# Projections and values of three attention layers as three fp32r products of split parts

## The diff under test

The inputs and weights of the query, key and value products are split into a high part of fp32r's 12 bits and a low rest, and each fp32 product becomes three fp32r products: high by high, high by low, low by high. The normalized input is turned three steps earlier, copied once as fp32 (into the memory of the normalized tile), once rounded as `xh` on ScalarE, and GpSimd subtracts to `xl`. The weights of both kinds of layer are loaded raw; at the end of the first expert layer VectorE combines the causal ones, ScalarE and VectorE split all of them, and they are stored in DRAM. Each attention layer loads its split weights from there. The projected tile now has four places, in the memory of `lo`. Cut to its core:

```diff
+        w_dram = nc.dram_tensor("w_dram", [2, 2, P, KC, 3, C], F32).ap()
...
-        wcau = sb("wcau", [P, KC, 3, C])
...
+        wraw = early_sb("wraw", [P, 2, KC, 3, C])
+        colscale = early_sb("colscale", [P, 2 * H])
+        usev = early_sb("usev", [P, 2 * H])
+        tail = xnT[:, 0, 0:2 * 64]
...
-                dve.wait_ge(loaded_cau, 32)
...
+        def combine_causal(dve, dst_all):
+
+            s_std, s_rec = colscale[:, 0:H], colscale[:, H:2 * H]
+            use, keep = usev[:, 0:H], usev[:, H:2 * H]
+            dve.tensor_scalar(use, use, 0.1, None, ALU.is_gt)
+            dve.drain()
...
+                        dst = columns(dst_all[:, k, n, c * P:(c + 1) * P])
...
+                wcomb = hots[:, 0:1024].rearrange("p (k a n) -> p k a n", k=KC, a=2)
+                whi = hots[:, 1024:4096].rearrange("p (m k a n) -> p m k a n", m=2, k=KC, a=3)
...
+                        combine_causal(dve, wcomb)
+                        dve.drain().then_inc(combined, 1)
+                        dve.wait_ge(whi_ready, 1)
+                        dve.tensor_tensor(wraw[:, 0, :, 0:2, :], wcomb, whi[:, 0, :, 0:2, :], ALU.subtract)
+                        dve.tensor_tensor(wraw[:, 0, :, 2, :], wraw[:, 0, :, 2, :], whi[:, 0, :, 2, :], ALU.subtract)
+                        dve.tensor_tensor(wraw[:, 1, :, :, :], wraw[:, 1, :, :, :], whi[:, 1, :, :, :],
+                                          ALU.subtract).then_inc(wlo_ready, 1)
...
+                        act.wait_ge(combined, 1)
+                        act.activation(whi[:, 0, :, 0:2, :].bitcast(F32R), wcomb, ACT.Copy)
+                        act.activation(whi[:, 0, :, 2, :].bitcast(F32R), wraw[:, 0, :, 2, :], ACT.Copy)
+                        act.activation(whi[:, 1, :, :, :].bitcast(F32R), wraw[:, 1, :, :, :], ACT.Copy).then_inc(whi_ready, 1)
...
+                        sp.wait_ge(wlo_ready, 1)
+                        for kind in range(2):
+                            sp.dma_start(w_dram[kind, 0], whi[:, kind, :, :, :]).then_inc(w_stored, 16)
+                            sp.dma_start(w_dram[kind, 1], wraw[:, kind, :, :, :]).then_inc(w_stored, 16)
+                        sp.wait_ge(w_stored, 64)
...
-            STEPS_ALL = range(-29, STEPS * NB + 26)
+            STEPS_ALL = range(-32, STEPS * NB + 26)
...
+                proj = lo[:, :, :].bitcast(F32)
...
-                xnT2 = own("xnT2", [P, 2, KC, T])
-                proj = own("proj", [P, 2, T])
+                xh = own("xh", [P, 2, KC, T], F32R)
+                xl = own("xl", [P, 2, KC, T], F32R)
+                xt = xn[:, :, :].rearrange("p t c -> p (t c)").rearrange("p (k t) -> p k t", k=KC)
+                wqk = own("wqk", [P, 2, KC, 2, C], F32R)
+                wv = own("wv", [P, 2, KC, C], F32R)
...
+                            b = batch_at(step, -27 + k)
+                            if b is not None:
+
+                                if k == 0:
+                                    pool.wait_ge(xh_ready, b + 1)
+                                pool.tensor_tensor(xl[:, b % 2, k, :], xt[:, k, :], xh[:, b % 2, k, :].bitcast(F32),
+                                                   ALU.subtract).then_inc(xl_ready, 1)
...
+                    def weights(first_batch):
+
+                        kind = 0 if causal(first_batch) else 1
+                        for part in range(2):
+                            sp.dma_start(wqk[:, part, :, :, :].bitcast(F32),
+                                         w_dram[kind, part, :, :, 0:2, :]).then_inc(wqk_loaded, 16)
+
+                    def value_weights(first_batch):
+
+                        kind = 0 if causal(first_batch) else 1
+                        for part in range(2):
+                            sp.dma_start(wv[:, part, :, :].bitcast(F32),
+                                         w_dram[kind, part, :, :, 2, :]).then_inc(wv_loaded, 16)
+
+                    weights(0)
+                    value_weights(0)
                     for step in STEPS_ALL:
+                        b = batch_at(step, -16)
+                        if b is not None and b % NBATCH == NBATCH - 1 and b + 1 < NB:
+
+                            sp.wait_ge(p_psum, 2 * KC * (b + 1))
+                            weights(b + 1)
+                        b = batch_at(step, 5)
+                        if b is not None and b % NBATCH == NBATCH - 1 and b + 1 < NB:
+
+                            sp.wait_ge(v_psum, 2 * (b + 1))
+                            value_weights(b + 1)
...
-                            act.activation(xnT2[:, b % 2, :, :], pb[:, bank:bank + 2, :], ACT.Copy).then_inc(xnT_ready, 1)
+                            act.activation(xt, pb[:, bank:bank + 2, :], ACT.Copy).then_inc(xt_ready, 1)
+                            act.wait_ge(xt_ready, b + 1)
+                            act.activation(xh[:, b % 2, :, :], xt, ACT.Copy).then_inc(xh_ready, 1)
...
-                            w = wcau if causal(b) else wfull
+                            if part == 0 and half == 0 and b % NBATCH == 0:
+                                pe.wait_ge(wv_loaded, 32 * (b // NBATCH + 1))
                             t = 2 * half + part
                             for k in range(KC):
-                                last = pe.matmul(pb[:, 7, part * C:(part + 1) * C], xnT2[:, b % 2, k, t * P:(t + 1) * P],
-                                                 w[:, k, 2, :], start=(k == 0), stop=(k == KC - 1))
+                                for n, (x, w) in enumerate(((xh, 0), (xh, 1), (xl, 0))):
+                                    last = pe.matmul(pb[:, 7, part * C:(part + 1) * C], x[:, b % 2, k, t * P:(t + 1) * P],
+                                                     wv[:, w, k, :], start=(k + n == 0), stop=(k == KC - 1 and n == 2))
...
+                            for n, (w, x) in enumerate(((0, xh), (0, xl), (1, xh))):
+                                last = pe.matmul(pb[:, 7, :], wqk[:, w, k, is_k, c * P:(c + 1) * P], x[:, b % 2, k, :],
+                                                 start=(k + n == 0), stop=(k == KC - 1 and n == 2))
...
-                        b = batch_at(step, -29)
+                        b = batch_at(step, -32)
                         if b is not None:
                             dve.drain()
                             for t in range(TPB):
                                 dve.bn_stats(stats[:, t, :], x_sb[:, b % NBATCH * TPB + t, :])
-                        b = batch_at(step, -28)
+                        b = batch_at(step, -31)
```

More of the change, by code:

```diff
@@ L66, in macaron_kernel @@
         ident = sb("ident", [P, P])
-        wfull = sb("wfull", [P, KC, 3, C])
         wfull_out = sb("wfull_out", [P, NG // 2, C])
-        wcau = sb("wcau", [P, KC, 3, C])
         wcau_out = sb("wcau_out", [P, NG // 2, C])
@@ L150, in prepare @@
         def prepare(sem, load, block_ctx):
-            carve = carver()
             wq_f = wq[:, :]
[L155 to L158, removed]
             loaded_x = sem("loaded_x")
             loaded_ffn = sem("loaded_ffn")
-            loaded_scales, loaded_cau = sem("loaded_scales"), sem("loaded_cau")
+            loaded_scales = sem("loaded_scales")
             loaded_router = sem("loaded_router")
@@ L178, in _ @@
             def _(act):
[L180 to L183, removed]
                 act.dma_start(router[:, :, :], ffn_router).then_inc(loaded_router, 16)
-                for dst, src in ((wcau[:, :, 2, :], cau_wv), (wcau_out[:, :, :], cau_wo), (wdec[:, :, :], dec_wqkv),
-                                 (wdec_out[:, :, :], dec_wout), (scale_b[:, :], ffn_scale), (wfull[:, :, 0, :], full_wq),
-                                 (wfull[:, :, 1, :], full_wk), (wfull[:, :, 2, :], full_wv),
+                act.dma_start(colscale[:, :], cau_std).then_inc(loaded_scales, 16)
+                act.dma_start(usev[:, :], cau_rec).then_inc(loaded_scales, 16)
+                for dst, src in ((wraw[:, 0, :, 0, :], cau_wq), (wraw[:, 0, :, 1, :], cau_wk), (wraw[:, 0, :, 2, :], cau_wv),
+                                 (wcau_out[:, :, :], cau_wo), (wdec[:, :, :], dec_wqkv),
+                                 (wdec_out[:, :, :], dec_wout), (scale_b[:, :], ffn_scale), (wraw[:, 1, :, 0, :], full_wq),
+                                 (wraw[:, 1, :, 1, :], full_wk), (wraw[:, 1, :, 2, :], full_wv),
                                  (wfull_out[:, :, :], full_wo), (bias_qk[:, 0, :], full_bq),
@@ L199, in _ @@
                 pool.drain()
-                pool.tensor_tensor(colscale, colscale, powers[:, 32:64], ALU.pow).then_inc(scales_ready, 1)
+                pool.tensor_tensor(colscale[:, :], colscale[:, :], powers[:, 32:64], ALU.pow).then_inc(scales_ready, 1)
                 pool.memset(ident[:, :], 0.0).then_inc(consts_zero, 1)
@@ L214, in _ @@
                 dve.tensor_scalar(wq_f, wq_f, 12582912.0, None, ALU.subtract)
-                dve.drain()
-                dve.wait_ge(loaded_cau, 32)
-                s_std, s_rec = colscale[:, 0:H], colscale[:, H:2 * H]
```

(87 more changed lines are left out.)

## The computation

```python
def _L1_ffn_ref(x, Wa, Wp, w_std, w_rec):          # causal layer
    Wb = Wa * col_scale[None, :]
    fused = x @ Wb
    ...
    Q_std = heads(fused[..., :q_std_end], Ds)
    K_std = heads(fused[..., q_std_end:k_std_end], Ds)
    V = heads(fused[..., k_std_end:v_end], D)
    Q_low = heads(fused[..., v_end:q_low_end], r)
    K_low = heads(fused[..., q_low_end:], r)
    use_ra = (w_rec > THRESHOLD)[None, :, None, None]
    q_tail = jnp.where(use_ra, K_low, Q_low)
    k_tail = jnp.where(use_ra, Q_low, K_low)
    Qf = jnp.concatenate([Q_std, q_tail], axis=-1)
    Kf = jnp.concatenate([K_std, k_tail], axis=-1)
    scores = jnp.einsum('bhtd,bhsd->bhts', Qf, Kf) * scale
    scores = jnp.where(causal[None, None], scores, jnp.finfo(scores.dtype).min)
    attn = jax.nn.softmax(scores, axis=-1)
    out = jnp.einsum('bhts,bhsd->bhtd', attn, V)
    return out.transpose(0, 2, 1, 3).reshape(Bx, Tx, C) @ Wp
def _L1_attn_ref(x, wq, bq, wk, bk, wv, bv, wo, bo):   # full layer
    q, k, v = (heads(x @ w.T + b) for w, b in ((wq, bq), (wk, bk), (wv, bv)))
    scores = jnp.einsum('bhqd,bhkd->bhqk', q, k) / jnp.sqrt(jnp.asarray(Hd, x.dtype))
    out = jnp.einsum('bhqk,bhkd->bhqd', jax.nn.softmax(scores, axis=-1), v)
    return out.transpose(0, 2, 1, 3).reshape(B, S, D) @ wo.T + bo
x = L0_attn_x                                       # 8 x 512 x 256, fp32
x = x + 0.5 * expert_layer(_layernorm(x))
x = x + decay_attention(_layernorm(x))
x = x + 0.5 * expert_layer(_layernorm(x))
x = x + 0.5 * _L1_ffn_ref(_layernorm(x), ...)
x = x + _L1_attn_ref(_layernorm(x), ...)
x = x + 0.5 * _L1_ffn_ref(_layernorm(x), ...)
return x
```

## The kernel as it stood

| | |
|---|---|
| time, median of 3 | 2044.51 us (2041.5 to 2048.58) |
| the profiled execution | 2040.02 us |
| its span | 2038.3 us |
| PE busy | 1652.3 us (81%) |
| DVE busy | 1448.2 us (71%) |
| ACT busy | 892.6 us (44%) |
| POOL busy | 793.5 us (39%) |
| DMA queue q1 | 115.14 MB |
| share of the last chain: PE, DVE, ACT | 43%, 11%, 4% |

### Profiler output for the unedited kernel

One profiled execution on the slowest core, in us unless ns is written; L12 is line 12 of the kernel. 1 busy time (PEld: TensorE's weight loads), 2 busy tenths in 40 slices (PEclk: granted clock), 3 DMA queues, 4 the chain that ended last, 5 costly groups with the idle time before them and its releaser, 6 DMA issues.

```text
span 2038.3 us, 30912 instructions
## 1 busy us (share of the span) xinstructions
PE 1652.3 (81%) x9606; PEld 832.9 (41%) x9607; DVE 1448.2 (71%) x4569; ACT 892.6 (44%) x1388; POOL 793.5 (39%) x1223
## 2 busy tenths in 40 slices
PE   2528249997383369999999999999999999999997
PEld 2418225556283134444444433333333344444443
DVE  5585446765854257788887888878887778888875
ACT  0102012211020135555555577776777755555544
POOL 3426521114365424444445522222222244444433
PEclk9999669995597578899999999999999999999979
DMA  6505300002053274344444444334334344444420
GB/s 230 174 20 148 102 20 0 0 0 73 26 151 95 51 87 64 55 59 64 64 64 64 64 64 61 51 49 64 59 53 63 50 63 74 75 74 75 75 44 22
DMA packets 95572, 137.21 MB, mean 67 GB/s; under 512 B 19243, under 2 KB 52792, under 8 KB 94400
## 3 DMA queue, kind: packets, MB, share of 16 engines
q1 hardware_dynamic: 84384, 115.14, 32.1%
q0 software_dynamic: 7680, 16.80, 3.1%
q10 hardware_dynamic: 3360, 3.48, 0.5%
HBM read 37.29 MB, written 25.17 MB: 31 GB/s over the span
## 4 chain that ended last, share of the span: by engine, by line
PE 43%; DVE 11%; ACT 4%; issue 4%; DVEq 2%; POOL 1%; SPq 1%; DMA 0%; POOLq 0%
PE pb L1326 10%; PE pb L1214 9%; PE pb L1281 8%; PE pb L1230 6%; PE pb L1262 4%; PE pb L1247 3%; ACT probs L1134 3%; DVE pb L1364 3%; DVE before_max L1360 2%; DVEq L1371 1%; DVE row_max L1373 1%; DVE stats L1414 1%; DVE x_sb L1408 1%; DVE o_t L1398 1%; PE pb L1295 1%
## 5 line engine op out<-in xcount | busy, mean ns | idle before, releaser
L1134 ACT ACTIVATE probs<-pb 128x1024 f32<-128x1024 f32 (+3 forms) x768 | 619.4, 809 | 400.3 <-PE pb L1214 397.9
L1024 POOL TENSOR_SCALAR_AFFINE_SELECT probs<-probs 128x256 f32<-128x256 f32 x512 | 208.0, 407 | 420.5 <-ACT probs L1134 413.7
L1360 DVE TENSOR_REDUCE before_max<-pb 128x2 f32<-128x256 f32 (+2 forms) x384 | 262.2, 683 | 150.6 <-PE pb L1230 150.4
L1357 DVE TENSOR_REDUCE row_max<-pb 128x2 f32<-128x1024 f32 x256 | 310.6, 1216 | 78.4 <-PE pb L1230 75.8
L1214 PE MATMUL pb<-qst,kst 50*128 50x512 f32 (+3 forms) x1536 | 345.7, 448 | 14.6 <-DMA qst<-shift 7.8
L1326 PE MATMUL pb<-probs,v_aug 128*32 128x512 f32 (+3 forms) x3072 | 337.9, 513 | 0.8 <-POOL probs L1024 0.5
L1214 PEld LDWEIGHTS pb<-qst,kst 50*128 50x128 f32 x1536 | 146.7, 188 | 467.2 <-issue 356.4
L1364 DVE CUSTOM_DVE_ANT_0 pb<-pb,mask_ts 128x128 f32<-128x128 f32 x1024 | 272.9, 309 | 32.1 <-PE pb L1230 32.0
L1230 PE MATMUL pb<-kst,qst 48*128 48x512 f32 (+3 forms) x1536 | 281.1, 364 | 7.3 <-ACT probs L1134 2.8
L1051 POOL TENSOR_TENSOR lo<-proj,hi 128x512 fp32r<-128x512 f32 x96 | 122.0, 1271 | 144.0 <-ACT hi L1164 137.2
L1230 PEld LDWEIGHTS pb<-kst,qst 48*128 48x128 f32 x1536 | 150.6, 193 | 30.9 <-ACT probs L1134 22.1
(11 more groups left out here) (182 smaller groups left out, 2235.0 us busy)
## 6 DMA issues: line engine op xcount, KB each, us to landing
qst<-hi SPq DMA_DIRECT2D x192, 128.0 KB, 4.2
kst<-hi SPq DMA_DIRECT2D x192, 128.0 KB, 4.5
slots_dram<-work SPq DMA_DIRECT2D x96, 128.0 KB, 2.0
qst<-lo SPq DMA_DIRECT2D x96, 128.0 KB, 5.1
kst<-lo SPq DMA_DIRECT2D x96, 128.0 KB, 5.1
work<-in_ffn_masks SPq DMA_DIRECT2D x8, 1024.0 KB, 5.6
xn_dram<-work SPq DMA_DIRECT2D x16, 512.0 KB, 3.9
qst<-shift SPq DMA_DIRECT2D x384, 4.0 KB
```

The costliest lines, as they stand in the source:

```text
L1024: pool.affine_select(out=diagonal, in_=diagonal, compare_op=ALU.is_ge, fill=0.0, base=0, pattern=[[0, 2], [1, P]], channel_multiplier=-1). ...
L1134: act.activation(probs[:, u % TPB, 2 * n:2 * n + 2, 0:width], pb[:, bank:bank + 2, 0:width], ACT.Exp, scale=HD ** -0.5).then_inc(unit_exp, 1)
L1357: last = dve.tensor_reduce(row_max[:, g, :, r % 8], pb[:, bank:bank + 2, :], AX_X, ALU.max)
L1360: dve.tensor_reduce(before_max[:, g, :, r % 8], pb[:, bank:bank + 2, 0:t * P], AX_X, ALU.max)
```

## On the chip

The edit cost 3.5% of the run time.

The changed kernel takes 2112.92 us (median; 2109.53 to 2120.24) against 2043.01 us before: ratio 1.035, interval 1.0311 to 1.0389. It is 70 us slower, where 55 us faster was forecast.

What follows compares the result with a forecast made beforehand. The prediction took TensorE to set the pace in the three attention layers, with VectorE near it. Sum: 2044 - 60 (TensorE saving) + 4, about 1988 us, range 1950 to 2022 us.

Steps and rivals of the forecast that it cites:

- the weights' preparation: First expert layer: causal combination moves from start to end, gaining a split and a 3.1 MB store; plus 0 to 10 us.
- The schedule, which the prediction priced at 4 us: Ahead of the first projection: an added ScalarE copy and GpSimd subtraction, some 4 us once.
- The size of the saving, 101 us of TensorE work: Attention projection and value steps: three fp32r products per fp32 one save 4.2 us a batch, about 101 us over 24 batches.
- That 60% of it reaches the end: Attention layers: of about 101 us TensorE time saved on the chain, 60% shortens the kernel, minus 60 us.
- That VectorE takes a part of the gain in the causal layers: Causal layers: VectorE, at 82%, nears TensorE and has crowded steps that hold it, so not all the saving arrives.
- The slower ending that the prediction named: Split and store bare before the second layer, 30 us; VectorE passes only 20 us of saving: 2055 us; slower 0.07.

## Review

### Why the prediction was wrong

The main cause of the loss is the granted clock of the causal layers. TensorE spends 224 us of the three attention layers at 1.2 GHz after the change and 46 us before (added up from the trace's record of the clock), and that costs some 60 of the 70.8 us between the two profiled runs; 11.5 us more were lost before the first batch ended, most of them in the weights' preparation. TensorE got more idle time in the causal layers from two sides: from the schedule that the split form brings along, and from the shorter products. The prediction's sum had no term for the clock and none for the steps that moved.

At full clock the change comes out about even. A causal batch takes 51.0 us before and 51.4 after, a full one 56.8 and 55.9 (length, busy time of PE, PEld, DVE, ACT, POOL, clock, DMA share, GB/s; before, then after):

```profile
936.20:987.20 51.00, 47.38 (x318) 21.44 (x320) 41.99 (x193) 29.68 (x52) 25.11 (x49) 1.00 0.47 64
1367.40:1424.20 56.80, 55.98 (x320) 21.43 (x316) 46.14 (x55) 40.30 (x52) 14.85 (x18) 1.00 0.39 57
```

```profile
843.10:894.50 51.40, 45.32 (x332) 23.41 (x332) 41.71 (x193) 30.40 (x53) 27.50 (x51) 1.00 0.45 63
1361.00:1416.90 55.90, 54.61 (x334) 23.38 (x334) 45.60 (x56) 41.24 (x52) 17.44 (x20) 1.00 0.40 58
```

That is 15 x 0.4 - 8 x 0.9 = -1 us over the layers (the first batch stands ahead of them). They lost 59 us all the same, about a third of the 178 us that came to be run at the lower clock. With the change's products replaced by fp32 ones and all else kept, the two batches took 52.8 and 57.8 us:

```profile
961.00:1013.80 52.80, 47.45 (x316) 21.40 (x316) 42.10 (x192) 30.39 (x53) 27.45 (x51) 1.00 0.45 62
1356.40:1414.20 57.80, 56.51 (x318) 21.48 (x318) 45.85 (x56) 41.22 (x52) 17.33 (x20) 1.00 0.36 57
```

So at full clock the schedule, with its copies, costs about 35 us (15 x 1.8 + 8 x 1.0), and the products give back about as much.

*The schedule, which the prediction priced at 4 us.* It counted the added ScalarE copy and GpSimd subtraction once, ahead of the first projection, and gave no price to statistics, normalization and transposes standing three steps earlier in every batch. Moved alone, in the kernel before with its fp32 products, those steps made it 39 us slower (2082.67 against 2043.53 us). In a causal batch the transposes had stood behind the last output tile, where TensorE waits for VectorE's output add in any case; now they stand behind the first output tile, on the chain (1.09 us), and the wait that they used to fill went from 0.4 to 1.4 us a batch. In the full layer they were on the chain before too (1.02 us), and it lost little. At full clock a causal batch went from 51.0 to 52.2 us, and the full layer from 455.4 to 458.7 us, 21 us in all; the rest came with the clock (106 us at 1.2 GHz against 46). With the change's products replaced by fp32 ones and all else kept, the time was 2116.97 us, no better than the 2112.92 us of the change: the loss is there without the three products.

*The clock, which the prediction did not look at.* It took the granted clock of 0.99 in the causal layers for given. In the first causal layer after the change, five of the six stretches at the lower clock begin within 3 us after a batch's last output add, where waits gather. Four runs show what brings it down. In a causal batch at full clock TensorE is idle for 3.6 us before and for 6.1 us after (length less PE's busy time above). With the earlier steps alone it is 4.7 us. With the rounding copy one step later, so that exponentials no longer wait behind two copies, it is 5.6 us; the first causal layer went from 406.2 to 374.6 us, its clock from 0.85 to 0.95, and the whole to 2072.42 us. With less VectorE work on top of that, and TensorE's work untouched, it is 3.8 us; the time at 1.2 GHz in the three layers fell from 147 to 50 us. With one product in place of three TensorE had less to do: the clock of the causal layers went to 0.65 and the whole to 2174.25 us. A stall and a shorter product act alike: both leave TensorE idle.

No single wait of TensorE in the first causal layer of the changed kernel is longer than 1.5 us. The Trainium skill, "TensorE: Matmul & The Clock Gate", section "A second HAM failure mode: psum-queue depth-cycling", tells of a kernel in which short idle times between groups of matmuls, being frequent enough, made the clock go back and forth between its two levels. This case's trace agrees: clocks of 0.85 and 0.88 in the causal layers, made of those two levels alone.

*The size of the saving, 101 us of TensorE work.* It was mis-sized. Three products of 512 columns take 0.90 us, not 0.64: the 0.43 us it used is a pair of products of 50 rows in two halves of the array, and the 0.14 us for 256 columns on all 128 rows, which it used for the values, gives 0.28 us for 512. Six of 256 columns take 0.91 us, not 0.85. With 1.06 us before, the saving is 0.16 x 8 + 0.15 x 4 = 1.9 us a batch, 45 us over 24 batches.

*That 60% of it reaches the end* was too low for the pace, and left the clock out. At full clock three products against fp32, in the changed schedule, took a causal batch from 52.8 to 51.4 us and a full one from 57.8 to 55.9 us, 1.4 and 1.9 us of the 1.9: TensorE did set most of the pace there, as the prediction said. With the later copy the whole went from 2105.47 to 2072.42 us, 33 of the 45 us. With the copy where the change has it, the first causal layer went from 391.2 to 406.2 us, at a clock of 0.85 instead of 0.94: the gain was paid back there, and the whole kept 4 us, less than the spread of the runs.

*That VectorE takes a part of the gain in the causal layers* was half right. With 8.6 us less VectorE work a batch, on top of the later copy, a causal batch lost 1.8 us, the clock stood at 1.00 and 0.94, and the kernel took 2014.75 us, 29 us less than before.

*The weights' preparation, priced at 0 to 10 us*, cost 9.2 us at the end of the first expert layer and gave 0.4 us back at the start. The slower ending that the prediction named, split and store standing bare for 30 us, did not happen.

Open: statistics, normalization and transposes were moved together, not one by one. With the later copy the second causal layer stayed at 405.4 us and a clock of 0.87. Up to its last two batches it was 10 us faster than in the changed kernel; then one stretch at 1.2 GHz lasts 61 us, in which TensorE has no projections left to do. In the changed kernel that stretch lasts 34 us and before the change 24; why it grew was not tried. The row of it (same columns as above):

```profile
1979.60:2041.00 61.40, 58.89 (x281) 27.93 (x279) 36.63 (x163) 22.32 (x38) 15.86 (x38) 0.50 0.02 6
```

Between the run with the earlier steps alone and the one with fp32 products and the later copy lie 23 us; 12 of them come before the first batch ends (829.3 to 841.3 us), the rest was not taken apart.

### What to carry to other kernels

Price a cheaper product with a row of the same rows and columns as it will have, and check the stage's granted clock: where other engines hold the pace, TensorE work that is saved becomes idle time, and that can lower the clock of all that is left, as here from 0.85 to 0.65 with one product in place of three. When a change needs extra passes ahead of a product, the steps that they land on are part of the change; move them alone in the old kernel and time that first (39 us here). Work that fills a wait is free where it stands and may not be where it goes. Put an added copy behind the work that the critical engine waits for, not ahead of it (40 us here).

### What the runs showed of the hardware

Less TensorE work can be more time: one product instead of three per step raised the time by 61 us, with the granted clock at 0.65 instead of 0.85 in the first causal layer and at 0.66 instead of 0.88 in the second. An fp32r product on 128 rows took 0.30 us for 512 columns in a row of three (0.90 us), and 0.42 us by itself, while two of 50 rows in two halves of the array took 0.43 us together. An fp32 product of 512 columns, at 1.06 us, thus takes as long as three and a half fp32r ones in a row. PE's busy share rises when the clock falls: 371.13 of 406.20 us at 0.85, 408.14 of 436.30 us at 0.65 with less work.
